# First attention of a 12-part block: key blocks taken large and small in turn, value product ahead of the row scores, value projection spread over the heads

## The edit

Each head takes its key blocks in the order 0, 7, 1, 6, 2, 5, 3, 4, and its row scores in the same order. Each block is handled by the same engines as before, except that it is now the position that is even or odd. The scores of blocks 0 to 3 use two PSUM banks, those of 4 to 7 a third one, and the fourth bank of `W` becomes the third of the ring. `p` has four buffers (sized 8, 3, 7 and 4 blocks) in place of three, and the exponent waits for the remainder four steps back, not three. In each step TensorE makes the value product ahead of the row scores. VectorE rounds by `max(p, p)` instead of a copy. The value projection goes like that of keys and queries: weights stationary, eight heads at a time, and the result is turned by TensorE; a quarter of it stays ahead of the heads. The bias of the output is added to x by GpSimd, no longer by VectorE. The first half of keys and queries is projected before the second half of the normalised x is turned.

```diff
...
-ACT_HI, POOL_LO = 4, 6
+KEYS = (0, 7, 1, 6, 2, 5, 3, 4)
+P_BLOCKS = (8, 3, 7, 4)
+DVE_LO = (1, 3)
...
         for which in range(2):
             yield "proj", 0, which, half
-    for t in range(3):
-        yield "v", t
+    for half in range(2):
+        yield "proj", 0, 2, half
     for n in range(-2, H1 + 1):
-        for j in range(TT):
-            yield from ring_at(n, j)
-def ring_at(n, j):
+        for p in range(TT):
+            yield from ring_at(n, p)
+def ring_at(n, p):
     if n + 2 < H1:
-        for b in range(j // HT + 1):
-            yield "row", n + 2, j, b
-    if n == -2 and j < TT - 3:
-        yield "v", j + 3
-    if j == 2 and 0 <= n + 1 < H1:
+        for b in range(KEYS[p] // HT + 1):
+            yield "row", n + 2, KEYS[p], b
+    if p == 2 and 0 <= n + 1 < H1:
         yield "x", n + 1
-    if n >= 0 and n % 8 == 4 and n // 8 < 3 and j in PROJ_AT:
-        which, half = divmod(PROJ_AT.index(j), 2)
-        yield "proj", n // 8 + 1, which, half
-    if j == 6 and set_before(n) is not None:
+    g, at = (n + 4) // 8, (n + 4) % 8
+    if (n, p) in ((-2, 1), (-2, 2)):
+        yield "vt", 0, p - 1
+    if 1 <= g < KT and at == 0 and p in PROJ_AT:
+        which, half = divmod(PROJ_AT.index(p), 2)
+        yield "proj", g, which, half
+    if 1 <= g < KT and at == 1 and p in (3, 5):
+        yield "proj", g, 2, p // 4
+    if 1 <= g < KT and at == 2 and p in (3, 5):
+        yield "vt", g, p // 4
+    if p == 6 and set_before(n) is not None:
...
+            m.vt = a("vt", [P, T])
...
-            m.p = [a(f"p{i}", [P, T]) for i in range(3)]
+            m.p = [a(f"p{i}", [P, n * P]) for i, n in enumerate(P_BLOCKS)]
+            m.p_hi = [a(f"p_hi{i}", [P, n * P], F32R) for i, n in enumerate(P_BLOCKS)]
+            low = a.at
+            m.p_lo = [a(f"p_lo{i}", [P, n * P], F32R) for i, n in enumerate(P_BLOCKS)]
...
     def ring_bank(key):
-        return Y[:, 2 + RING[key] % 2, :]
+        return (Y[:, 2, :], Y[:, 3, :], W[:, 3, :])[RING[key] % 3]
...
+    def att1_scores(s):
+        j = KEYS[s % TT]
+        if j < HT:
+            return W[:, 0:2, :].rearrange("p b c -> p (b c)")[:, j * P:T]
+        return W[:, 2, (j - HT) * P:HALF]
...
+                b = m.bias_o[:, :].rearrange("p (one d) -> p one d", one=1).broadcast_to((P, TT, D))
+                pool.wait_ge(sem("turn_in"), (c.ts[1] + 1) * HT)
+                pool.wait_ge(sem("aux"), c.aux)
+                nc.gpsimd.tensor_tensor(x[:, :, :], x[:, :, :], b, ALU.add).then_inc(sem("a1_x_biased"), 1)
+                pool.wait_ge(sem("a1_x_biased"), 1)
                 def lo(s):
-                    h, j = divmod(s, TT)
                     wait_hi(pool, s)
-                    w = att1_cols(j)
-                    nc.gpsimd.tensor_tensor(m.p_lo[j % 4][:, w], m.p[s % 3][:, w], m.p_hi[j % 4][:, w].bitcast(F32), ALU.subtract)\
+                    w = att1_cols(s)
+                    nc.gpsimd.tensor_tensor(m.p_lo[s % 4][:, w], m.p[s % 4][:, w], m.p_hi[s % 4][:, w].bitcast(F32), ALU.subtract)\
...
+                    cols, bias = slice(half * HALF, (half + 1) * HALF), m.bias_qk[:, 3 * g + which:3 * g + which + 1]
+                    if which == 2:
+                        nc.scalar.activation(m.vt[:, cols], ring_bank(key), ACT.Identity, bias=bias).then_inc(ring_freed(key), 1)
+                    else:
+                        nc.scalar.activation(m.stage_hi[which][:, cols], ring_bank(key), ACT.Identity, bias=bias)\
+                            .then_inc(sem("a1_stage_hi"), 1)
...
                 def exponent(s):
-                    j = s % TT
-                    if s >= 3:
-                        wait_lo(act, s - 3)
+                    if s >= 4:
+                        wait_lo(act, s - 4)
                     act.wait_ge(sem("a1_st"), s + 1)
-                    src = W[:, 2 * (s % 2):2 * (s % 2) + 2, :].rearrange("p b c -> p (b c)")[:, j * P:T]
-                    nc.scalar.activation(m.p[s % 3][:, att1_cols(j)], src, ACT.Exp, scale=HD1 ** -0.5).then_inc(sem("a1_exp"), 1)
+                    nc.scalar.activation(m.p[s % 4][:, att1_cols(s)], att1_scores(s), ACT.Exp, scale=HD1 ** -0.5).then_inc(sem("a1_exp"), 1)
...
             def att1_call(c):
                 m = att[ATT1]
                 dve.wait_ge(sem("aux"), c.aux)
-                b = m.bias_o.rearrange("p (one d) -> p one d", one=1).broadcast_to((P, TT, D))
-                dve.wait_ge(sem("turn_in"), (c.ts[1] + 1) * HT)
-                chain.link(nc.vector.tensor_tensor(x[:, :, :], x[:, :, :], b, ALU.add))
...
-                def values(t):
-                    key = ("v", t)
+                def values(g, half):
+                    key = ("vt", g, half)
                     ring_full(dve, key)
-                    nc.vector.tensor_tensor(m.vo[:, t, :], ring_bank(key), m.bias_v, ALU.add).then_inc(ring_freed(key), 1)
+                    nc.vector.tensor_copy(m.vo[:, half * HT:(half + 1) * HT, g * P:(g + 1) * P],
+                                          ring_bank(key).rearrange("p (t c) -> p t c", c=P)).then_inc(ring_freed(key), 1)
...
-                    j = s % TT
                     if s >= 4:
                         dve.wait_ge(sem("a1_pv"), s - 3)
                     dve.wait_ge(sem("a1_exp"), s + 1)
-                    w = att1_cols(j)
-                    nc.vector.tensor_copy(m.p_hi[j % 4][:, w], m.p[s % 3][:, w]).then_inc(sem("a1_hi_dve"), 1)
+                    w = att1_cols(s)
+                    p = m.p[s % 4][:, w]
+                    nc.vector.tensor_tensor(m.p_hi[s % 4][:, w], p, p, ALU.max).then_inc(sem("a1_hi_dve"), 1)
                 def lo(s):
-                    j = s % TT
                     wait_hi(dve, s)
-                    w = att1_cols(j)
-                    nc.vector.tensor_tensor(m.p_lo[j % 4][:, w], m.p[s % 3][:, w], m.p_hi[j % 4][:, w].bitcast(F32), ALU.subtract)\
+                    w = att1_cols(s)
+                    nc.vector.tensor_tensor(m.p_lo[s % 4][:, w], m.p[s % 4][:, w], m.p_hi[s % 4][:, w].bitcast(F32), ALU.subtract)\
...
-                            chain.sig(nc.vector.tensor_copy(m.xs[h % 2][:, 0:TT], mx[:, 0:TT]))
+                            chain.sig(nc.vector.tensor_tensor(m.xs[h % 2][:, 0:TT], mx[:, 0:TT], mx[:, 0:TT], ALU.max))
...
-                def values(t):
-                    if t == 0:
-                        for unit in range(2, 2 + KT):
-                            weights_ready(unit)
-                    bank, full = ring(("v", t))
-                    for k in range(KT):
-                        ins = mm3(bank, *xt(t // HT, k, *blk(t % HT)), *weights(2 + k), k == 0, k == KT - 1)
+                def turn_values(g, half):
+                    ring_done(pe, ("proj", g, 2, half))
+                    bank, full = ring(("vt", g, half))
+                    for t in range(HT):
+                        ins = nc.tensor.transpose(bank[:, t * P:(t + 1) * P], m.vt[:, half * HALF + t * P:half * HALF + (t + 1) * P], ident[:, :])
...
                 def scores(s):
-                    h, j = divmod(s, TT)
+                    h, p = divmod(s, TT)
+                    j = KEYS[p]
                     if s >= 2:
                         pe.wait_ge(sem("a1_exp"), s - 1)
-                    if j == 0:
+                    if p == 0:
                         pe.wait_ge(sem(f"a1_x{h % 2}"), 16 * (h // 2 + 1))
-                    first, key = 2 * (s % 2), m.k[h // 2 % 3][:, j * P:(j + 1) * P]
+                    key = m.k[h // 2 % 3][:, j * P:(j + 1) * P]
                     for half in (1, 0) if j < HT else (1,):
                         lo, hi = max(j * P, half * HALF), (half + 1) * HALF
-                        nc.tensor.matmul(W[:, first + half, lo - half * HALF:HALF], key, m.q[h % 4][:, lo:hi], start=True, stop=half != j // HT)
+                        bank = W[:, half if j < HT else 2, :]
+                        nc.tensor.matmul(bank[:, lo - half * HALF:HALF], key, m.q[h % 4][:, lo:hi], start=True, stop=half != j // HT)
                     diag = j % HT * P
-                    nc.tensor.matmul(W[:, first + j // HT, diag:diag + P], ident_r[:, :], m.mask_t_r[:, :], start=False, stop=True)                        .then_inc(sem("a1_st"), 1)
+                    nc.tensor.matmul(bank[:, diag:diag + P], ident_r[:, :], m.mask_t_r[:, :], start=False, stop=True)\
+                        .then_inc(sem("a1_st"), 1)
...
+                for which in range(2):
+                    project(0, which, 0)
+                turn(c.ts[1])
+                turned_out(c.ts[1])
+                for which in range(2):
+                    project(0, which, 1)
                 for half in range(2):
-                    for which in range(2):
-                        project(0, which, half)
-                for t in range(3):
-                    values(t)
+                    project(0, 2, half)
                 release(("proj", 0, 1, 1), "a")
...
                             scores(s)
```

(80 more changed lines are left out.)

95 lines of the change are left out of this document (46 added, 49 removed).

## What the kernel has to compute

```python
x = x + 0.5 * _L1_ffn_ref(_layernorm(x, axis=-1), ...)
x = x + _L1_attn_ref(_layernorm(x, axis=-1), Wq, bq, Wk, bk, Wv, bv, Wo, bo)
x = x + 0.5 * _L1_ffn_ref(_layernorm(x, axis=-1), ...)

def _L1_attn_ref(x, Wq, bq, Wk, bk, Wv, bv, Wo, bo):
    q = (x @ Wq.T + bq).reshape(b, l, h, hd).transpose(0, 2, 1, 3)
    k = (x @ Wk.T + bk).reshape(b, l, h, hd).transpose(0, 2, 1, 3)
    v = (x @ Wv.T + bv).reshape(b, l, h, hd).transpose(0, 2, 1, 3)
    scores = jnp.einsum('bhqd,bhkd->bhqk', q, k) / math.sqrt(hd)
    scores = jnp.where(causal, scores, -jnp.inf)
    out = jnp.einsum('bhqk,bhkd->bhqd', softmax(scores), v)
    return out.transpose(0, 2, 1, 3).reshape(b, l, d) @ Wo.T + bo
```

## The kernel as it stood

| what | before |
|---|---|
| median of 3 runs | 3311.83 us (3311.65 to 3314.04) |
| the profiled execution's own time | 3312.73 us |
| its span, and granted TensorE clock | 3310.9 us, 0.929 |
| TensorE, VectorE, ScalarE, GpSimd busy in the span | 2846.6, 1836.1, 1304.7, 1218.2 us |
| stage of the 32 heads, 889 to 1412 us of the span | 523 us |

### Profiler output for the unedited kernel

The page is one execution under the profiler, slowest core; times in us unless marked ns, Lnnn a source line. Parts: engine busy times, 40 slices in busy tenths (PEclk is TensorE's granted clock), DMA queues, the critical chain, the costliest instruction groups (busy, mean ns, idle before and its releaser), DMA issues. The chain is left out here.

```text
span 3310.9 us, 41018 instructions
## 1 busy us (share of the span) xinstructions
PE 2846.6 (86%) x13928; PEld 2321.6 (70%) x13928; DVE 1836.1 (55%) x3643; ACT 1304.7 (39%) x2427; POOL 1218.2 (37%) x727
## 2 busy tenths in 40 slices
PE   7999999997788888887667678989999898989877
PEld 6787787786566666665455457877777777777765
DVE  4534434545566666555454456666666665656663
ACT  3333333332256555622332213544444443534441
POOL 4454445443467666731120222323132231323222
PEclk9999999998899998998687789999999999999988
DMA  3222222222111111011110110001010000000001
GB/s 114 86 95 94 88 95 86 87 89 91 37 41 30 21 23 30 21 61 61 48 48 33 67 51 20 20 19 38 0 38 10 29 19 19 19 19 19 20 26 54
DMA packets 36856, 154.36 MB, mean 47 GB/s; under 512 B 7496, under 2 KB 8520, under 8 KB 36752
## 3 DMA queue, kind: packets, MB, share of 16 engines
q1 hardware_dynamic: 36752, 153.01, 14.7%
HBM read 137.82 MB, written 2.10 MB: 42 GB/s over the span
## 5 line engine op out<-in xcount | busy, mean ns | idle before, releaser
L694 POOL TENSOR_TENSOR w_lo<-raw,w_hi 128x1024 fp32r<-128x1024 f32 (+1 forms) x288 | 572.0, 1998 | 661.6 <-ACT w_hi L860 659.4
L810 POOL TENSOR_TENSOR a_p_lo<-a_p,a_p_hi 128x1024 fp32r<-128x1024 f32 (+2 forms) x192 | 325.0, 1717 | 178.8 <-ACT a_p_hi L1128 122.9
L860 ACT ACTIVATE w_hi<-raw 128x1024 fp32r<-128x1024 f32 (+1 forms) x272 | 224.7, 843 | 343.5 <-PE Y L406 127.1
L761 POOL TENSOR_TENSOR a_rot<-a_rot,a_by_sin 128x640 f32<-128x640 f32 x64 | 100.3, 1567 | 681.2 <-DVE a_by_sin L1528 681.2
L404 PE MATMUL W<-xt_hi,w_hi 128*128 128x512 f32 (+1 forms) x672 | 266.9, 397 | 18.4 <-issue 7.5
L405 PE MATMUL W<-xt_hi,w_lo 128*128 128x512 f32 (+1 forms) x672 | 265.2, 395 | 0.0
L406 PE MATMUL W<-xt_lo,w_hi 128*128 128x512 f32 (+1 forms) x672 | 265.2, 395 | 0.0
L1566 DVE TENSOR_TENSOR a_pt_lo<-Y,a_pt_hi 128x512 fp32r<-128x512 f32 (+3 forms) x384 | 210.2, 553 | 74.3 <-ACT a_pt_hi L1046 71.7
L1046 ACT ACTIVATE a_pt_hi<-Y 128x512 fp32r<-128x512 f32 (+3 forms) x384 | 186.9, 491 | 149.7 <-PE Y L2132 147.2
L1119 ACT ACTIVATE a_p<-W 128x1024 f32<-128x1024 f32 (+7 forms) x256 | 165.1, 650 | 194.3 <-POOL a_p_lo L810 111.4
L404 PE MATMUL W<-w_hi,xt_hi 128*128 128x512 f32 x592 | 210.6, 356 | 22.7 <-POOL w_lo L694 10.0
(11 more groups left out here) (298 smaller groups left out, 7554.0 us busy)
## 6 DMA issues: line engine op xcount, KB each, us to landing
raw<-in_weights SPq DMA_DIRECT2D x168, 768.0 KB, 4.2
a_k<-a_stage_hi SPq DMA_DIRECT2D x64, 64.0 KB, 2.3
a_q<-a_stage_hi SPq DMA_DIRECT2D x64, 64.0 KB
x<-in_x SPq DMA_DIRECT2D x2, 1024.0 KB, 7.6
a_k<-a_stage_lo SPq DMA_DIRECT2D x32, 64.0 KB, 2.3
a_q<-a_stage_lo SPq DMA_DIRECT2D x32, 64.0 KB
out<-x SPq DMA_DIRECT2D x1, 2048.0 KB, 7.1
f_bias<-in_ffn_b SPq DMA_DIRECT2D x6, 256.0 KB
```

Of the source, the lines that this page charges most:

```text
L694: nc.gpsimd.tensor_tensor(w_lo[to][:, lo:hi], raw[:, slot, lo:hi], w_hi[to][:, lo:hi].bitcast(F32), ALU.subtract).then_inc(sem(f"w_lo_{par ...
L810: nc.gpsimd.tensor_tensor(m.p_lo[j % 4][:, w], m.p[s % 3][:, w], m.p_hi[j % 4][:, w].bitcast(F32), ALU.subtract)\
L860: nc.scalar.activation(w_hi[slot][:, lo:hi], raw[:, slot, lo:hi], ACT.Sign if sign else ACT.Copy)\
```

## Timing with the edit

The edit saved 0.61% of the run time.

The changed kernel takes 3293.31 us (median of 5, 3289.85 to 3296.96) against 3311.83 us: a ratio of 0.9939, 95% interval 0.9928 to 0.995. That is 18.5 us less, where 62 us less were forecast. Its profiled execution took 3289.85 us (span 3288.0 us), so the span of the two traces differs by 22.9 us.

The account below looks back on a forecast made before the run. The prediction took the order of the blocks to bound the heads, no engine filling their 523 us. Its terms, -65 + 15 - 13 = -63 us, gave 3250 us, between 3188 and 3315, faster with chance 0.86.

Parts of the forecast that it names:

- 16.3 us a head, to 14.3 us: The 32 heads: with large and small blocks in turn, 523 us fall to 458 us, 65 us less.
- GpSimd's 122.9 us of waiting: In the heads: GpSimd's idle time until the next head's first rounding, laid to the order of the blocks.
- VectorE's operations on SBUF held while GpSimd runs: In the heads: a VectorE operation on 4 columns took 0.96 us, ending at 1174.16, a GpSimd pair at 1174.15.
- A denser GpSimd holds more of them: In the heads: GpSimd working more densely holds more VectorE operations, estimated nine per head, 3.2 us.
- estimate of nine a head: VectorE operations held per head, each at a third of 0.96 us, 3.2 us a head together.
- GpSimd's 11.1 us and 3.2 us of holds a head: Each head: GpSimd's busy time of 11.1 us plus 3.2 us for held VectorE operations gives 14.3 us.
- The values in the heads, 15 us back: The values of 24 heads move into the stage: 72 matmuls at about 0.2 us cost 15 us.
- Ahead of the heads, 13 us less: Without the values between, the first head's rows pass in about 9 us instead of 22.
- Value product first, counted as nothing: In each step of the heads, TensorE's value product ahead of the row scores was given no effect.

## Looking back

### Why the prediction was wrong

The forecast was 62 us less, measured were 18.5 us less (ratio 0.9939, 0.9928 to 0.995). The direction was right; the size was off by more than three times, and nearly all of that lies in the heads, which were to give 50 us and gave 5.7 (521.9 to 516.2 us).

**What took the gain, shown.** The main cause is that GpSimd's subtractions hold VectorE, 44 us of the heads' time in the changed kernel. Interleaving the blocks does take GpSimd's wait at the start of each head away (120.3 us ahead of the first block's subtraction before, 12.3 after), but it lays VectorE's short operations on SBUF beside GpSimd's long subtractions, which also read SBUF, and VectorE is held until the subtraction ends. The rounding of 128 columns took 257 ns on average before and 1942 ns after; VectorE's busy time in the heads rose from 339 to 448 us with one instruction more, and the others waited for it. When GpSimd's subtractions were replaced by fills of about the same length that read nothing, VectorE's busy time fell to 310 us and the heads to 472.0 us; with the same fills in the old order the heads took 536.4 us. So the change as a whole is worth 50 to 64 us in the heads once the holds are gone, and 5.7 us with them; the order of the blocks alone wasn't tried. The same operation, the rounding of 128 columns, took 1942 ns beside the subtractions and 386 ns beside the fills; 28 of the 32 beside the fills took 285 to 293 ns, and the other four, of 1082 and 1083 ns, ran beside a subtraction that the edit left in place (`w_lo`) and ended 0.15 us behind it. In the old order the small blocks, whose rounding and remainder are VectorE's, came in the second half of a head, away from GpSimd's 8 us on the large ones, and their operations on 128 columns ran nearly free (257 and 281 ns); there it was the rounding of 512 columns, beside the large blocks, that was held (1134 ns, the shortest 415).

**"16.3 us a head, to 14.3 us": the step that failed.** The prediction divided the stage by 32, took the mean for what interleaving can shorten, and gave every one of the 32 heads 14.3 us. But the heads are unequal. Three of them hold projections of queries and keys and took 27 to 29 us, and every third one holds an output's turning. The twelve heads numbered 4 to 7, 12 to 15 and 20 to 23, in which the projections and what follows them fall, took 225.0 us before and 223.6 us after, 18.6 each. The twelve ordinary ones, 8 to 11, 16 to 19 and 24 to 27, took 14.6 us each before and 14.5 after. So 52 of the 59 us by which the heads exceed 32 times 14.3 lie in the twelve with the projections, and 15 of the 59 were foreseen as the values' work. What bounds those twelve wasn't tried; without the holds they still took 17.9 us each. GpSimd's 122.9 us of waiting were read rightly as a lack in each head, 2.3 to 3.2 us in most of them; but the waits moved elsewhere, as all its waits for a rounding still came to 169.9 us, where they were 178.8.

**VectorE's operations on SBUF held while GpSimd runs: shown beside GpSimd's subtractions.** The prediction read it from one operation on 4 columns of 0.96 us. All 31 of them in the heads of the kernel before (shortest, median and longest in ns), and the same with fills in place of the subtractions (mean ns):

```profile
L1690 DVE TENSOR_TENSOR a_mx<-a_mx x31: 154/962/971, 889.4 to 1380.7; 128x4 f32<-128x4 f32 x31
```

```profile
L1696 DVE TENSOR_TENSOR a_mx<-a_mx 128x4 f32<-128x4 f32 x31 | 4.6, 150 | 0.1
```

In the kernel before 16 of the 31 took 962 to 971 ns, and each of these ended 0.02 us behind an operation of GpSimd; the other 15 took 154 to 164 ns. VectorE's reductions of 512 row scores out of PSUM weren't held: 685 ns on average before, 693 at most, and 690 with the fills. Beside fills the 4-column operation was free; of VectorE's operations in the old order only its copies were held by them (833 ns on average for 512 columns, the shortest 418). "A denser GpSimd holds more of them" came half: GpSimd was hardly denser, busy 354.3 of 523 us before and 354.6 of 516.2 after, yet of VectorE's operations that took over 1.5 times the shortest of their kind and ended within 0.4 us behind one of GpSimd's there were 89 before and 147 after, 2.8 and 4.6 a head. So the estimate of nine a head was too high and that of a third of 0.96 us too low: the 147 took 1.06 us each beyond the shortest of their kind.

**GpSimd's 11.1 us and 3.2 us of holds a head: right in sum by luck.** An ordinary head was to take GpSimd's 11.1 us of work and 3.2 us for holds, 14.3 us, and it took 14.5. But without GpSimd's reads it took 12.6 us and not 11.1, and the holds made it 1.9 us longer and not 3.2. Over the 32 heads the holds cost 44 us of time, where 102 were counted: the heads with GpSimd's subtractions of `p` gone took 472.0 us, just what was forecast with them (473). The holds were foreseen, and added to GpSimd's work, though it is VectorE that they lengthen: taking the reads away took 138 us off its busy time, 4.3 us a head, of which a third shows in the time. It was busy 448 of 516 us, 14.0 us a head, GpSimd 355.

**The values in the heads, 15 us back.** The 0.2 us a matmul fits, 435.60 us for 2026 of them; TensorE's busy time in the projections within the heads rose from 36.1 us for 144 matmuls to 53.3 us for 216, 0.24 us for each of the 72. The 15 us weren't seen as such in the time: the twelve heads with the projections, which now hold the value projections too, took 1.4 us less than before. Whether these cost nothing, or something else gained as much, wasn't tried apart.

**Ahead of the heads, 13 us less.** Right in kind, too small. From the first row score to the first exponent it took 35.3 us and takes 15.7 us: 19.6 us less. The rows start 6.7 us earlier besides, in the stretch where the first half is now projected before the second half is turned; which part of the change gives these wasn't tried apart.

**Value product first, counted as nothing.** With the row scores first again the heads took 523.6 us in one trace, where the changed kernel's take 516.2 to 518.6, so it is worth 5 to 7 us of them: without it the heads would have gained next to nothing.

**Not foreseen: 14.9 us lost where nothing was changed.** TensorE's stream ahead of the last attention became 73 instructions longer, and the loop of that attention, 1720 instructions that ran six passes without a load of code before, had code loaded again in two of eight passes (78 packets of 16384 bytes instead of 60), at 6 to 7 us each. With 183 increments of an unused semaphore put ahead of it, 256 instructions further on together with the 73, the packets were 61 and the stretch 13.7 us shorter than in the changed kernel (15.0 us with nearly as many spread over four places). The reloads come with a stop of TensorE at the head of the pass: the loads begin at 2254.0 us, where a pass begins anew, and TensorE's first matmul of it comes at 2258.37 after 5.97 us of idle time. The kernel before went back to the start of the same loop without a load in six passes. That the loop so came back to the same place of a block of code was the author's reckoning; the runs show that with the loop 256 or 255 instructions further on than in the kernel before, the packets fell from 78 to 61 both times. Why two passes of eight are hit, and three when the row scores came first again or VectorE rounded by a copy, with TensorE's code of the same length, stays open. 4.5 us of the 22.9 us between the two spans were gone before the attention began and aren't the change's.

### What to carry to other kernels

Before evening out a loop, look at its passes one by one: a mean over unequal passes promises what only the ordinary ones could give. When the operations of one engine are held by those of another, as VectorE's were here by GpSimd's, ask not only how much each does but what will now run side by side: short operations of one beside long ones of the other were drawn out to the end of the long one (1942 ns on average for 128 columns, where the shortest took 278). And when a kernel gets longer by a few instructions, compare the stages behind the change too, with the count of instruction packets (here 73 instructions more, 78 packets where there were 60, and 14.9 us).

### What the runs showed of the hardware that was not expected

- A TensorE loop of 1720 instructions ran six passes without a load of code in one place and was loaded again in two or three passes of eight in another, at 6 to 7 us a time. Eight traces agree: 60 or 61 packets in the old place, 78 or 87 in the new one.
- 183 increments of a semaphore in a row held TensorE idle for 25.34 us, 0.14 us each.
- A copy on VectorE (no second input) is held by GpSimd's subtraction as much as an operation with two inputs is (1932 and 1942 ns for 128 columns). In the old order it was still held by fills, which only write: 833 ns on average for 512 columns, where 422 ns is the free one. The maximum of a value with itself, on 512 columns beside the same fills in the changed kernel, took 685 ns, 694 at most, and so wasn't held.
